# Moving the router's layer normalisations from VectorE to ScalarE

### Which function is being tuned?

```python
x = L0_attn_a_x                                  # 2 x 2048 tokens, 256 wide
x = x + attention(layernorm(x))                  # 16 heads of 16
x = x + layernorm(x) @ ffn.T                     # ternary weight 256 x 256
x = x + mixture(layernorm(x))                    # 8 experts, top 2; its router:
#   rh = silu(h @ router_w1.T)                   # 256 -> 128
#   logits = rh @ router_w2.T                    # 128 -> 8
#   probs = softmax(logits); rw, sel = top_k(probs, 2)
x = x + layernorm(x) @ ffn.T                     # the same ternary weight
layernorm(v) = (v - mean(v)) / sqrt(var(v) + 1e-5)
```

### What was edited?

The router's eight normalisations (`norm.apply` for steps 8 to 15) are issued by ScalarE, as Identity with a scale and a shift, at the head of step n - 3 of its list, ahead of that step's high half and Silu. Before, VectorE issued them, as subtract and multiply, at the end of its step n - 3, behind addition and moments. The wait for the store of the block that used the same buffer goes with them.

```diff
@@ ScalarE's list of phase_middle
                 for n in range(2 * SBLK):
-                    if n + 3 < SBLK:
+                    if n + 3 < 2 * SBLK:
+                        before = n + 3 - SBLK
+                        if before >= XN_SLOTS:
+                            act.wait_ge(xn_stored[(norm.base + n + 3) % XN_SLOTS], before // XN_SLOTS * 16)
                         norm.apply(act, n + 3, True)
                     if n + 1 < 2 * SBLK:
                         norm.high(act, n + 1)
@@ VectorE's list of phase_middle
                     if n == 0:
                         dve.wait_ge(w1_hi_done, 1)
                         dve.tensor_tensor(w1_lo[:], w1_raw[:], w1_hi[:].bitcast(F32), ALU.subtract).then_inc(w1_lo_done, 1)
-                    if SBLK <= n + 3 < 2 * SBLK:
-                        before = n + 3 - SBLK
-                        if before >= XN_SLOTS:
-                            dve.wait_ge(xn_stored[(norm.base + n + 3) % XN_SLOTS], before // XN_SLOTS * 16)
-                        norm.apply(dve, n + 3)
```

### What does the profiler show before the change?

The page is one execution under the profiler, slowest core; times in us unless marked ns, Lnnn a source line. Parts: engine busy times, 40 slices in busy tenths (PEclk is TensorE's granted clock), DMA queues, the critical chain, the costliest instruction groups (busy, mean ns, idle before and its releaser), DMA issues. The chain is left out here.

```text
span 1992.2 us, 32487 instructions
## 1 busy us (share of the span) xinstructions
PE 1805.1 (91%) x11313; PEld 1099.8 (55%) x11313; DVE 1164.8 (58%) x1546; ACT 960.5 (48%) x1867; POOL 1001.7 (50%) x1345
## 2 busy tenths in 40 slices
PE   6958999999999999999998756999999999999945
PEld 5813333333333333333332645888888888888835
DVE  5567778787877878787783874333333333333324
ACT  5605666666666666666667521333333333333323
POOL 4715335353344444425446526666666666666622
PEclk9958999999999999999999876999999999999978
DMA  5695265382735628364331551335365363663332
GB/s 174 161 156 136 70 110 155 101 184 81 127 117 115 166 86 164 110 110 141 117 101 69 219 218 53 70 80 187 69 201 186 86 201 67 200 199 70 65 95 85
DMA packets 115207, 254.17 MB, mean 128 GB/s; under 512 B 16143, under 2 KB 63957, under 8 KB 110933
## 3 DMA queue, kind: packets, MB, share of 16 engines
q1 hardware_dynamic: 88924, 205.50, 37.3%
q0 software_dynamic: 26128, 46.59, 10.5%
HBM read 167.06 MB, written 84.97 MB: 127 GB/s over the span
## 5 line engine op out<-in xcount | busy, mean ns | idle before, releaser
L811 ACT ACTIVATE at_probs<-at_ps_s 128x512 f32<-128x512 f32 (+3 forms) x1280 | 595.1, 536 | 387.6 <-PE at_ps_s L757 199.8
L835 DVE TENSOR_REDUCE at_mx<-at_ps_m 128x2 f32<-128x1024 f32 (+3 forms) x640 | 657.9, 1061 | 158.7 <-PE at_ps_m L713 81.1
L713 PE MATMUL at_ps_m<-at_k,at_q 96*128 96x512 bf16 (+3 forms) x1280 | 367.6, 360 | 35.0 <-PEq L294 15.6
L757 PE MATMUL at_ps_s<-at_q,at_k 108*128 108x512 bf16 (+3 forms) x1280 | 369.3, 356 | 22.5 <-DVE at_q L853 11.6
L1364 PE MATMUL mx_ps_x<-w_buf,mx_h_hi 128*128 x1136 | 363.6, 401 | 0.0
L1323 POOL DMA_INDIRECT mx_got<-xn_d,rows_g x284 | 274.0, 965 | 174.4 <-PE mx_ps_h L1357 98.8
L775 PE MATMUL at_ps_o<-at_probs,at_v 128*32 128x512 f32 (+3 forms) x2560 | 303.1, 546 | 3.7 <-ACT at_o_t L819 1.1
L757 PEld LDWEIGHTS at_ps_s<-at_q,at_k 108*128 108x128 bf16 x1280 | 107.8, 98 | 347.4 <-ACT at_probs L811 246.6
L1364 PEld LDWEIGHTS mx_ps_x<-w_buf,mx_h_hi 128*128 128x128 f32 x1136 | 208.8, 189 | 44.5
L1488 DVE TENSOR_TENSOR mx_a_lo<-mx_ps_a,mx_a_hi 128x512 fp32r<-128x512 f32 x71 | 49.1, 691 | 310.6 <-ACT mx_a_hi L1458 310.6
L1364 PE MATMUL mx_ps_x<-w_buf,mx_h_lo 128*128 x568 | 225.0, 396 | 0.0
(11 more groups left out here) (207 smaller groups left out, 2626.2 us busy)
## 6 DMA issues: line engine op xcount, KB each, us to landing
wexp<-ex_out SPq DMA_DIRECT2D x96, 512.0 KB, 2.9
w_buf<-wexp SPq DMA_DIRECT2D x32, 1536.0 KB, 12.7
ex_raw<-win_t SPq DMA_DIRECT2D x80, 256.0 KB, 4.9
ex_taps<-taps_t SPq DMA_DIRECT2D x64, 256.0 KB, 4.5
qk_parts<-pj_part SPq DMA_DIRECT2D x32, 384.0 KB, 2.8
at_q<-qk_parts SPq DMA_DIRECT2D x48, 256.0 KB, 9.1
at_k<-qk_parts SPq DMA_DIRECT2D x48, 256.0 KB, 19.4
mx_got<-xn_d,rows_g POOLq DMA_INDIRECT x284, 2.8
```

The costliest lines, as they stand in the source:

```text
L713: ins = pe.matmul(ps_m[:, slot, i, 0:width], qb[b][0:QK_ROWS, h, rows:rows + P], kb[b][0:QK_ROWS, h, ch * 512:ch * 512 + width], start=Tru ...
L757: ins = pe.matmul(ps_s[:, s % S_BANKS, 0:width], kb[b][0:S_ROWS, h, u * P:(u + 1) * P], qb[b][0:S_ROWS, h, q0:q0 + width], start=True, sto ...
L811: act.activation(probs[:, unit % 2, h, 0:width], ps_s[:, s % S_BANKS, 0:width], ACT.Exp, scale=SCORE_SCALE).then_inc(exped, 1)
L835: dve.tensor_reduce(mx[:, q % 2, qt, 2 * pair:2 * pair + 2, ch], ps_m[:, slot, :, 0:width], AX.X, ALU.max).then_inc(slot_read, 1)
```

### How long did it take before?

| what | value |
|---|---|
| time, median of 3 runs | 1994.35 us |
| the profiled execution's own time | 1994.04 us |
| its span | 1992.2 us |
| busy share: TensorE, VectorE, ScalarE, GpSimd | 91%, 58%, 48%, 50% |
| window 1120 to 1130 us: TensorE, VectorE, ScalarE busy | 8.02, 9.93, 2.05 us |
| window 1130 to 1140 us: TensorE, VectorE, ScalarE busy | 5.90, 9.93, 3.93 us |
| window 1150 to 1160 us: TensorE, VectorE, ScalarE busy | 10.00, 6.25, 5.16 us |

### What was predicted before the run?

VectorE was taken to bound the kernel ahead of the router, TensorE from 1147 us on. About 3.9 us saved, 1.3 given back and faster slow steps made 5.2 us, arriving whole: 1989.4 us, range 1987.4 to 1992.8.

### Did it help?

The kernel needs nearly the same time, 0.22% less.

The changed kernel takes 1988.35 us (median of 18 runs, 1981.31 to 1991.78). The kernel before, run beside it, takes 1992.22 us (median of 18, 1985.55 to 2001.65). The ratio is 0.9978, with a 95% interval of 0.9967 to 0.9988: about 4.4 us less, between 2.4 and 6.6 us (the two medians by themselves are 3.87 us apart). The span of the profiled execution fell from 1992.2 to 1986.7 us.

A forecast was written before the change was run, and what follows sets the result against it.

The forecast's parts named there:

- three normalisations of about 1.3 us: Ahead of the first logits: moving them takes about 3.9 us off VectorE's chain, first logits at 1136.1 instead of 1139.99 us.
- the first Silu 2.0 us sooner: At the router's start: the first Silu comes at about 1135.5 us instead of 1137.48.
- the pause would go and the clock stay up: Router: without TensorE's 2.26 us pause and at 2.4 GHz, two slow steps fall to 3.6 us; otherwise only about 2 us gained.
- The term that was mis-sized: Router steps holding a normalisation: ScalarE takes 3.6 us against TensorE's 3.24, giving back 1.3 us over four steps.
- 5.2 us up to the last Silu: End of the router: the last Silu comes near 1159.8 us instead of 1165.01; the serial rest is unchanged.
- the two slow steps of the kernel before: Router steps that ran at 5.98 and 4.33 us, expected to fall to 3.6 if the clock stays at 2.4 GHz.
- The forecast's way to a slower kernel: Router: TensorE pauses in every step hold 1.2 GHz through four, 2.7 us each, ending near 2000 us; chance of slower 0.05.
- Table loads between Identity and Silu: ScalarE in the router: Identity was claimed to need no table load beside Silu, as in the last layer's trace.

### Why was the prediction right, and where its sizes were off?

**The main cause.** VectorE had no idle time while it finished the first layer's blocks, and three normalisations of 1.3 us each stood in its list ahead of the router's first logits. On ScalarE, which stood idle for 2.7 to 3.4 us in each of these steps, they cost nothing that shows. Two of its lines in the kernel before, with the idle time at the end:

```profile
1125.63 1.02 ACT L192 ACTIVATE rt_xt_hi<-rt_ps_t 128x1024 fp32r<-128x1024 f32 x1 [2.73 <-PE rt_ps_t L184]
...
1130.10 1.02 ACT L192 ACTIVATE rt_xt_hi<-rt_ps_t 128x1024 fp32r<-128x1024 f32 x1 [3.44 <-PE rt_ps_t L184]
```

From the addition of block 5 to the last Silu the kernel took 40.10 us before and 33.70 us after the change. With those three normalisations alone on ScalarE, and the other five left on VectorE, it took 33.21 us; with the five alone moved, behind their step's Silu, 41.94 us. The three are the gain. Each of these lengths is from one execution; the whole times, with many executions each, go with them: ratios to the kernel before of 0.9978, 0.9975 and 1.0006.

**The gain has two halves.** The first is the path itself: the first logits come 3.85 us sooner behind the same addition (11.23 against 15.08 us). The forecast was 3.9 us, from three normalisations of about 1.3 us, with the first Silu 2.0 us sooner. It held: the first Silu comes 1.99 us sooner (10.58 against 12.57 us behind the addition). The other 1.86 us lie between it and the logits: in TensorE's list the transposes of router block 2 stand there, and they no longer wait for the third normalisation.

The second is the clock. Before, TensorE paused 2.26 us for the last of the three normalisations, and from 0.9 us behind that pause it ran at the lower level, 1.2 GHz, for 6.8 us, with a Silu after 7.03 us, the pause included, and the next after 4.33 us, where 3.23 is the pace at 2.4 GHz. The forecast was that the pause would go and the clock stay up, and both happened: the granted clock is 1.00 through the router. That the pause brought the clock down was only argued then. It is shown now: with TensorE given 2.30 us of useless products in the pause, and all else as before, the clock stayed at 1.00 and the part behind the first logits fell from 25.02 to 21.90 us. The two halves are 3.85 and 3.12 us, 6.97 in all, where the three normalisations alone on ScalarE brought 6.89 us. The Trainium skill, "TensorE: Matmul & The Clock Gate", section "HAM oscillation — how this bites in real kernels", describes a kernel whose TensorE comes back at the lower clock from each wait of about 3 to 5 us for a transfer; these runs agree that a wait brings the clock down, and differ in its length, as 2.26 us were enough here.

**The term that was mis-sized.** The forecast was that ScalarE would become the longer engine in the router's steps that hold a normalisation, at 3.6 us against TensorE's 3.24, and give back 1.3 us. The mechanism is right: ScalarE has no idle time there. But its step measures 3.35 us, and with the last five normalisations back on VectorE the stretch is only 0.49 us shorter. The sum of the durations is 2.07 + 1.02 + 0.60 = 3.69 us, and each of the three overlaps with the next by 0.11 or 0.12 us (a normalisation at 1141.63, the high half at 1143.60, the Silu at 1144.50, the next normalisation at 1144.98). The trace of the kernel before had shown this: a high half of 1.03 us starts at 1106.76 us and the normalisation behind it at 1107.69, 0.10 us ahead of its end. Of operations that follow one another without a wait, the starts are what adds up, not the durations. The forecast took off 0.09 us where 0.34 was due. The Trainium skill, "ScalarE: Activation LUTs", section "What ACT_TABLE_LOAD costs", says that back-to-back ACTIVATEs overlap by about 93 ns, and the trace of the changed kernel is near that, with 0.09 to 0.12 us.

**The sum.** Forecast were 5.2 us up to the last Silu; the stretch got 6.40 us shorter. From the first to the last Silu the forecast was 24.3 us and the trace has 23.12, and the ScalarE steps, four of them 0.25 us shorter than forecast, are 1.0 of these 1.2 us. The rest is a slip of the forecast's own sum: four steps of 3.6 and three of 3.24 us make 24.1, not 24.3 us. It also took the two slow steps of the kernel before by two measures: 5.98 us is from logits to logits (from Silu to Silu it was 7.03 us), and 4.33 us is from Silu to Silu. Behind the stretch the kernels take the same 751.4 us to the end of the mixture, so no new wait took anything back there. The time was forecast at 1989.4 us, 0.25% below the kernel before, and 1988.35 was measured, with a ratio of 0.9978, that is 0.22% less. The interval, 0.12 to 0.33% less, has the bound of 0.2% inside, so that the change is faster is shown, and that it is faster by over 0.2% is not. That the time came within 1.1 us of the forecast is luck in part: the kernel before, from which the forecast counted at 1994.35 us, had a median of 1992.22 us over more executions, and the whole got about 4.4 us shorter where the stretch got 6.40.

**What did not happen.** The forecast's way to a slower kernel was that ScalarE's longer steps open pauses which hold the clock down. They lengthen a router step by 0.12 us (3.35 against 3.23), and the clock stayed at 1.00. Table loads between Identity and Silu did not come either: one load of 1.28 us, ahead of the first Silu, serves both.

**The placing mattered as much as the engine.** When the first three normalisations stayed on VectorE and the rest stood ahead of the Silu in ScalarE's list, ScalarE waited 7.92 us for VectorE's block, the first Silu came behind that wait, and the stretch took 44.26 us. The change has no such wait, since it moves all eight.

### What carries over to other kernels?

Look at the stretch and ask which engine has no idle time there; work that takes 1.37 us on a VectorE without idle time was cheaper on a ScalarE with idle time, at 2.07 us. Where it filled ScalarE's list it was not: the five normalisations of the router's own steps cost 0.49 us. Then look for TensorE's pause that the moved work caused: if the granted clock falls right behind it, the pause costs more than its length (another 3.1 us behind a pause of 2.26 us here), which is read from the windows' clock. Price a list of ScalarE by the distance of starts, and look at what each new wait at the head of a list holds up behind it.

### What did the runs show of the hardware?

- A pause of TensorE of about 2 us around the first router step was followed by half the clock, 0.6 to 1.2 us behind its end, in all four kernels that had one: 2.26 us before the change; 2.26 us with the last five normalisations on ScalarE behind their step's Silu; 2.25 us with these five ahead of it, where a second pause of 3.83 us followed; and 2.05 us in the changed kernel with VectorE's time put back by unused moments. How long the clock then stays down differs: 3.4 us with VectorE's time put back, 6.8 us before the change, and 10.2 us in both kernels with the last five on ScalarE. The three kernels whose longest pause there was 0.75 to 1.32 us kept the upper level.
- Eight transposes of 128x128 take 1.03 us at the granted clock of 1.00 and 1.91 us at 0.50 in the kernel before.
- Executions differ where the code is the same. The addition of block 5, up to which VectorE runs the same operations in all seven kernels, starts between 1123.46 and 1129.37 us. From the last Silu to the end, where the code is the same again, six of the seven kernels have 826.7 to 827.5 us and the changed one 829.1. That is as much as the change itself brings, so a difference of 0.2% needs the stretch of the trace and many runs of the whole beside it.
